# Rounding and splitting the first two feed-forward weight tiles during the scans

**Profile.** How to read it: one execution, slowest core, us unless ns; L and a number is a source line. 1 busy time by engine, 2 the same in 40 slices (tenths; PEclk the granted TensorE clock), 3 DMA queues, 4 the chain that set the end, 5 groups by cost and what they waited for, 6 DMA issues and landing times.

```text
span 420.1 us, 6199 instructions; the slowest of 8 cores (415.5 to 420.1 us)
## 1 busy us (share of the span) xinstructions
PE 365.1 (87%) x2234; PEld 307.7 (73%) x2234; DVE 298.1 (71%) x478; ACT 245.9 (59%) x385; POOL 235.3 (56%) x154
## 2 busy tenths in 40 slices
PE   5889777777625999998899999999999889979996
PEld 2228555555414999986799999999898679969995
DVE  1978999999986666686567666676677568943354
ACT  2456877777742365652768669697667373361520
POOL 1028799999542002445566868888783254654550
PEclk9966999999985999998999999999999989997999
DMA  7759800000004466420275523321510003548001
GB/s 196 224 165 251 214 1 0 2 0 1 2 15 160 134 209 233 127 76 8 92 226 131 147 75 80 94 79 52 142 59 1 2 18 134 164 148 257 33 2 51
DMA packets 9246, 42.07 MB, mean 100 GB/s; under 512 B 992, under 2 KB 1120, under 8 KB 7680
## 3 DMA queue, kind: packets, MB, share of 16 engines
q1 hardware_dynamic: 9216, 41.68, 33.8%
HBM read 41.12 MB, written 0.56 MB: 99 GB/s over the span
## 4 chain that ended last, share of the span: by engine, by line
PE 50%; DVE 25%; ACT 8%; issue 7%; POOL 6%; DMA 2%; SPq 0%; DVEq 0%; ACTq 0%; POOLq 0%
PE bank L363 16%; DVE state L948 12%; PE bank L1575 6%; PE bank L1383 6%; PE bank L1458 5%; PE bank L1510 4%; POOL e_w L550 3%; PE bank L1489 3%; ACT bank L641 2%; DVE x L991 2%; PE bank L1392 2%; DVE u L916 2%; DMA small<-small 2%; POOL c_p L545 2%; PE bank L1432 1%
## 5 line engine op out<-in xcount | busy, mean ns | idle before, releaser
L504 POOL TENSOR_TENSOR drive<-du,Brow 128x1024 f32<-128x1024 f32 x30 | 70.2, 2356 | 13.9 <-DVE state L948 8.3
L948 DVE TENSOR_TENSOR_SCAN state<-bank,drive 128x512 f32<-128x512 f32 x64 | 73.2, 1200 | 0.5 <-PE bank L1313 0.5
L391 POOL TENSOR_TENSOR c_w<-c_raw,c_w 128x1024 fp32r<-128x1024 f32 (+1 forms) x24 | 51.0, 2123 | 36.8 <-ACT c_w L710 36.8
L550 POOL TENSOR_TENSOR e_w<-e_raw,e_w 128x2048 fp32r<-128x2048 f32 (+1 forms) x9 | 40.9, 4539 | 28.7 <-ACT e_w L801 19.8
L1575 PE MATMUL bank<-e_xT,e_w 128*128 128x256 f32 x384 | 51.6, 297 | 2.9 <-POOL e_w L550 2.9
L1575 PEld LDWEIGHTS bank<-e_xT,e_w 128*128 128x128 f32 x384 | 50.5, 205 | 4.3 <-POOL e_w L550 3.9
L641 ACT ACTIVATE bank<-delta,aneg 128x512 f32<-128x512 f32 x64 | 43.8, 688 | 7.3 <-DVE state L948 7.1
L1360 PE MATMUL bank<-ident,state 128*128 128x128 f32 x128 | 17.4, 279 | 23.2 <-DVE state L948 23.2
L1360 PEld LDWEIGHTS bank<-ident,state 128*128 128x128 f32 x128 | 13.8, 141 | 30.2 <-DVE state L948 29.9
L1383 PEld LDWEIGHTS bank<-f_xT,f_w 128*128 128x128 f32 x264 | 34.4, 201 | 1.8 <-DVE f_w L398 1.0
L1383 PE MATMUL bank<-f_xT,f_w 128*128 128x256 f32 x264 | 35.3, 293 | 0.1
(11 more groups left out here) (182 smaller groups left out, 802.9 us busy)
## 6 DMA issues: line engine op xcount, KB each, us to landing
e_raw<-expert_w SPq DMA_DIRECT2D x8, 1536.0 KB, 8.5
f_raw<-ffn_w SPq DMA_DIRECT2D x11, 768.0 KB, 4.5
c_raw<-attn_w SPq DMA_DIRECT2D x16, 512.0 KB, 4.2
Brow<-B_rows SPq DMA_DIRECT2D x3, 1024.0 KB, 12.5
c_raw<-attn_w SPq DMA_DIRECT2D x8, 256.0 KB, 3.9
v_w_first<-value_w SPq DMA_DIRECT2D x1, 1536.0 KB, 13.6
state<-x_gate SPq DMA_DIRECT2D x1, 1024.0 KB, 9.5
Brow<-B_rows SPq DMA_DIRECT2D x2, 512.0 KB, 6.5
```

The costliest lines, as they stand in the source:

```text
L391: eng.tensor_tensor(c_w[:, p % 2, 1, at:to], c_raw[:, at:to], c_w[:, p % 2, 0, at:to].bitcast(F32), ALU.subtract).then_inc(c_wlo[w], 1)
L504: nc.gpsimd.tensor_tensor(drive[:, n % 2, two], du[:, two, :], bc(Brow[:, n, :].unsqueeze(1), [P, 2, S]), ALU.mult).then_inc(a_drive_pool, 1)
L550: nc.gpsimd.tensor_tensor(e_w[e % E_SPLIT][:, 1, first:last], e_raw[:, e % E_RAW, first:last], e_w[e % E_SPLIT][:, 0, first:last].bitcast( ...
L948: nc.vector.tensor_tensor_scan(state[:, n % 2, t], bank[at % DECAY_BANKS][:, :], drive[:, n % 2, t], 0.0, ALU.mult, ALU.add).then_inc(a_sc ...
```

**Starting point.**

| what | value |
|---|---|
| time, median of 3 runs | 436.35 us (421.57 to 436.59) |
| time of the profiled execution | 422.04 us |
| its span on the slowest core | 420.1 us (cores: 415.5 to 420.1) |
| busy: TensorE, its weight loads | 365.1 us (87%), 307.7 us (73%) |
| busy: VectorE, ScalarE, GpSimd | 298.1 us (71%), 245.9 us (59%), 235.3 us (56%) |
| chain of waits, by engine | TensorE 50%, VectorE 25%, ScalarE 8%, issue 7%, GpSimd 6%, DMA 2% |
| chain of waits, VectorE line 948 (scans) | 12% |
| chain of waits, VectorE line 991 | 2% |

**Computes.**

```python
# layer 0: a selective state-space scan over 512 steps, gated, added to x
dA = jnp.exp(d_t[..., None] * A)
state = state * dA + (d_t * u_t)[..., None] * B_t[:, None, :]
y_t = jnp.einsum('ben,bn->be', state, C_t)
...
y = (y + D[None, :, None] * u) * jax.nn.silu(z)
x = x + jnp.tanh(g_xattn[0]) * y
# layer 0: feed-forward, 512 -> 1408 -> 512, on the normalized rows of x
g = jnp.einsum('th,ih->ti', xf, gate_w) * gate_s
u = jnp.einsum('th,ih->ti', xf, up_w) * up_s
out = jnp.einsum('ti,hi->th', jax.nn.silu(g) * u, down_w) * down_s
x = x + jnp.tanh(g_ffn[0]) * out
# layer 1: cross-attention with 16 heads, then 8 routed experts of width 256
...
```

**Patch.** Tiles 0 and 1 of the network's weights are rounded on ScalarE at the end of the rounds n = 12 and n = 13 of the scan, behind their fourth decay; tile 2 is rounded where all three were. On GpSimd the two splits stand directly behind the last drive, ahead of the scaling of `ds_gain` and its two waits.

```diff
+HI_AT = 12, 13
...
+            for t in range(F_RAW):
+                split_ffn(nc.gpsimd, t)
             pool.wait_ge(ds_loaded, 16)
             pool.wait_ge(gains_ready, 1)
             nc.gpsimd.tensor_scalar(ds_gain[:, :], ds_gain[:, :], gains[:, 2:3], 1.0, ALU.mult, ALU.mult
                                     ).then_inc(f_gain, 1)
-            for t in range(F_RAW):
-                split_ffn(nc.gpsimd, t)
             norm_pool(pool, fn, FFN_ORDER)
...
                     if n and t == 2:
                         weigh_state(n - 1)
+                if n in HI_AT:
+                    ffn_hi(HI_AT.index(n))
...
             weigh_state(NS - 1)
-            for t in range(F_SPLIT):
-                ffn_hi(t)
+            ffn_hi(F_SPLIT - 1)
```

**After the run.** The kernel now needs 1.4% less time.

The changed kernel took 415.84 us, median of 4 runs (415.65 to 416.26). The kernel before, in its runs beside it, had a median of 430.71 us (421.57 to 436.59), and in the 31 runs beside the first experiments one of 421.96 us (419.1 to 449.7). Some executions fall into a disturbed state in which TensorE is granted a lower clock; all ratios here leave them out. The ratio after to before is 0.9862, with a 95% interval of 0.9826 to 0.9898: 1.4% less time.

The account below looks back on a forecast made before the run. The prediction took VectorE to bound the scans, the two residual additions held by GpSimd's splits the stretch after, and TensorE the network. 422.0 less 5.8 gave 416.2 us; it predicted 416 us, range 412 to 431 us.

Parts of the forecast that it names:

- The splits hold the additions back until GpSimd is done: Between scans and network: line 991's two residual additions, both operands in SBUF, take 7.18 us beside GpSimd's 7.26 us of splits.
- 7.18 less 2 x 0.69 gives 5.8 us: Line 991's two additions, 7.18 us together, fall to 0.69 us each like line 988's once the splits leave the path.
- The third rounding (of weight tile 2) and its load come earlier: Before the network: with TensorE's shorter pause, this may give a microsecond more; not counted in the sum.
- The roundings cost nothing in the scans: End of the scans: ScalarE gets 2.85 us of roundings, idles 2.57 of 10 us and runs ahead, so no cost.
- The shorter pause of TensorE: Before the network: TensorE's pause shortens, which with the earlier third rounding and load may give a microsecond; not counted.
- The network should simply start earlier: Feed-forward network after the additions: bound by TensorE, it should only start earlier; no separate gain was given.
- 416 us, and which time it is set against: Whole kernel: 422.0 less 5.8 gives 416.2 us, 1.4% less; within 2% was given a chance of 0.82.
- the range to 431 us: Whole kernel: upper end set high because earlier timed runs lie between 421.57 and 436.59 us, a spread the change leaves alone.

**Why the prediction was right in its time and wrong in a part of its reasons.**

The main cause of the measured outcome: GpSimd's two weight splits stood between the last scan and the network, and there held up a row of steps. With the splits put back behind the scans, and the roundings left early, the kernel took 421.79 us, 1.0016 times the time before (0.997 to 1.0062); with the splits under the scans it takes 415.84 us.

- **The splits hold the additions back until GpSimd is done: right.** The additions took 7.18 us beside the splits and 1.41 us with the splits moved. The ends fit instruction by instruction on core 2 before: the first split ended at 124.14 us and the first addition at 124.69; the second split ended at 127.97 and the second addition at 128.51. With one operand in PSUM and the splits left beside them, they took 1.40 us. This agrees with the Trainium skill, "SBUF — State Buffer", section "SBUF: two separate sides": VectorE and GpSimd share a pair of SBUF ports under an exclusive lock, which a VectorE instruction with two SBUF inputs needs when GpSimd's instruction reads SBUF.
- **7.18 less 2 x 0.69 gives 5.8 us: the sum was right, its attribution was not.** The network began 5.79 us sooner on core 2. But I put all of it down to the additions. With one operand in PSUM and the splits left behind the scans, the additions were free, and the ratio was only 0.997 (0.9932 to 1.0007): the powers of the norm, which GpSimd computes, still waited in its queue behind the splits until 127.95 us, and the network's first product came only 1.5 us sooner. With the powers also put ahead of the second split, that split held the norm's subtractions (4.66 instead of 1.58 us), the first product came 1.9 us sooner, and the ratio was 0.9994.
- **The third rounding (of weight tile 2) and its load come earlier, "which may give a microsecond more": the step that failed.** I put this term at nothing ("I don't count on it"), and it was no bonus but a condition: without it the kernel took 6.3 us more, and nothing was gained. With the splits moved and only the load of tile 2 put back to its old time, the kernel took 422.17 us instead of 415.84, as slow as before, because ScalarE rounds that tile ahead of the network's input; with the same late load, and that rounding put behind the input's, it took 415.89 us. The change brings its gain because an early split also frees the raw buffer early (its next load was issued at 113.42 us on core 2 instead of 124.17). I had listed this move and not asked what stood behind it in ScalarE's queue.
- **The roundings cost nothing in the scans: right.** Four scans took 4.55 us before and after, and the first gate product stood at 119.89 and 119.87 us. But ScalarE did not run far ahead of the scans, as I had said: in the chain of waits before, the last full round passes through one of its decays (0.61 us from 109.85), which itself had waited 0.25 us for VectorE.
- **The shorter pause of TensorE: right, and small.** On core 2 the half-clock stretch went from 13.6 to 6.8 us, and 48 products from 7.76 to 7.09 us.
- **"The network should simply start earlier": so it did with the change, but a sooner start does not always pay.** How much it saved hung on when TensorE was granted its full clock again. With the additions' operand in PSUM and the splits left behind the scans, the half clock of the slowest core lasted until 137.2 us, as before the change (137.1), though its first product came 1.5 us sooner; 48 products took 8.49 us. On another core of that execution the half clock ended at 131.2 us, 48 products took 6.82 us, and the span was 411.7 us against 418.5 for the same core before. So the ratios of the variants are not their waits alone, and how the 6 us divide among the waits is not shown.
- **That the slowest core gained 5.9 us, close to the sum's 5.8, is in part luck.** The median cores of the two dies gained 6.7 and 6.1 us. The slowest core before also ran from 191.8 to 195.2 us at half clock (0.51 granted); core 2 after had no such stretch between 130 and 200 us. The slowest core after, core 3, was at half clock from 116.7 to 120.1 us too, and its last turns and sums took 4.44 us (1.97 + 2.47) against 2.82 (1.09 + 1.73) on core 2 before. Yet its first product came only 0.56 us behind that of core 2 after, and its span was 4.0 us longer; from 330 to 340 us it was granted 0.66 of the clock against 0.83. No run shows which core will lose clock there.
- **416 us, and which time it is set against: a step that failed as well.** The sum started from the profiled execution, 422.0 us, and gave 1.4%, which is the measured ratio. But the median of before that stood beside it was 436.35 us, against which 416 us reads as 4.7%, and a change of that size was never argued. In 31 later runs the kernel before had a median of 421.96 us, which bears out the start of the sum and not the 436.35 us. I also stretched the range to 431 us on the ground that the change leaves that spread alone. The four runs after lie within 0.61 us. Nothing in the runs ties this to the change: variants of it reached 448 us too.

**What to carry to other kernels.**

When an instruction on the path is stretched by a neighbour, take the stretch away on paper and walk every queue once more: what stands behind the neighbour's instruction in its own queue, what buffer it frees, and which in-order engine meets that buffer's load next. Here four steps in turn took over most of the same 6 us (additions, powers, subtractions, a rounding behind a load), and the only variant as fast as the change was one in which none of them waited. GpSimd's splits cost nothing here under scans that read one operand from PSUM: four scans took 4.55 us beside them and 4.55 us before. And look at every core and its granted clock before you read a variant's ratio: one that freed the additions alone brought single cores to 411.7 us and left the kernel at 0.997.

**What the runs showed of the hardware that I had not expected.**

- A VectorE instruction with one SBUF tensor was held as well: a subtraction and scaling of 128x256 from SBUF to SBUF took 3.50 us beside a GpSimd split, 0.41 without. The batch statistics of 128x512, also with one SBUF input, were not (1.27 us for two beside a split, 1.28 without), nor was the scan with one operand in PSUM. The Trainium skill, "SBUF — State Buffer", section "Who interferes with whom", counts `tensor_scalar` among the instructions that can enter a mode which takes the shared pair; the 3.50 us agree, though no row shows the mode itself.
- With work queued on both sides, the two engines took turns: in the kernel before each of the two additions waited for one split (3.36 and 3.90 us), and the second split took 3.68 us instead of 3.43.
- A blocked instruction counts as busy. The profile of before shows VectorE busy and waiting for nothing on its line 991, so neither idle times nor releasers point at GpSimd; the mean duration against that of a like instruction does.
